# Subject matrices fetched by indirect DMA, no arithmetic on GpSimd, weight remainders one slice at a time

## The diff under test

Five things change. The 8 x 32 rows of the subject matrices are stored to memory (`mats`), and GpSimd gathers the 128 rows of each tile with one indirect DMA; `select` goes. The rotation tables move from GpSimd to VectorE. The weights are laid out by slices of the hidden width, and all eight remainders are VectorE's: two before the first attention, one at its end, five inside the first MLP group. Values of the new keys are no longer copied into a masked tile (`part_v`); the matmul reads the 32 rows that it needs, and the outputs of even and odd sequences go to two PSUM banks. Tiles 2 and 3 have their queries rotated ahead of the first attention, and some copies move from VectorE to ScalarE.

```diff
+MIX = (0, 1, 4, 5)
 # GpSimd
-            select(1); rope_tables(TCK, ...); select(2); select(3); rope_tables(TCQ, ...)
...
+            def subject(n):
+                g.indirect_dma_start(MSEL[:, n, :], None, mats, bass.IndirectOffsetOnAxis(SIDX[:, n:n + 1], 0)).then_inc(s_msel[n // 2], 16)
...
-            for i in range(NPIECE // 2):
-                rest_piece(i)
+            pool.wait_ge(s_sidx, 1)
+            pool.wait_ge(s_mst, 16)
+            for n in range(SQ):
+                subject(n)
             pool.wait_ge(s_oidx, 1)
+            for k in range(SQ):
+                if k > 0:
+                    for n in range(SQ):
+                        subject(SQ * k + n)
+                old(k)
             pool.wait_ge(s_nidx, 1)
...
-            for k in range(SQ, NQ):
-                old(k)
-                part_v(k - 1)
-                new(k)
+            for k in range(NQ):
+                if k >= SQ:
+                    old(k)
+                new(k)
 # ScalarE
+            act.dma_start(mats.rearrange("(h p) c -> p h c", p=P), MALL[:]).then_inc(s_mst, 16)
...
-            high_piece(NPIECE - 2)
-            high_piece(NPIECE - 1)
+                if p in (3, 5):
+                    high_piece(NF - 2 + p // 4)
 # VectorE
             def blocks(p):
-                dve.wait_ge(s_selp, p + 1)
+                dve.wait_ge(s_msel[p], 32)
...
+            rope_tables(TCK, TSK, 1, s_tck)
             keys_rotated(0)
             blocks(3)
+            keys_rotated(1)
             writers()
-            keys_rotated(1)
...
             rope_q(1)
-            for p in range(3, NPAIR):
+            q_sum(3)
+            rope_q(2)
+            q_sum(4)
+            rope_q(3)
+            for p in range(5, NPAIR):
                 q_sum(p)
-                if p > 3:
-                    rest_piece(p)
             q_inverse(SQ, NQ, 2)
+            rest_piece(0)
+            rest_piece(1)
...
-            rope_q(2)
             normalise(0)
             maxima(1)
-            probs_t(0, True)
-            rope_q(3)
+            probs_t(0, 1)
...
+            rest_piece(2)
...
+                    if S == 1 and i < 3:
+                        rest_piece(4 + i)
 # TensorE
-                wait(pe, s_xt, n - 1)
-                o = PS[:, n % 2, 0:2 * P]
+                wait(pe, s_xt, n - 3)
+                o = PS[:, MIX[n % 4], 0:2 * P]
...
             def keys_t(k):
...
+                wait(pe, s_ot, k - 1 if k in (2, 3, 4) else k if k > 4 else 0)
                 tr(ring(k, 1)[:, 0:P], KV1[u][:, 0:P])
...
             def weigh_v(k):
-                pe.wait_ge(s_pta, 2 * k + 2)
-                pe.wait_ge(s_vm, k + 1)
+                pe.wait_ge(s_pta, k + 1)
+                pe.wait_ge(s_ptb, k + 1)
                 for b in range(QB):
...
+                    bank = ring(k, 1 + b % 2)[:, 0:P].rearrange("p (h c t) -> p h c t", h=2, c=2)
...
+                    if b > 1:
+                        pe.wait_ge(s_avb, (QB - 1) * k + b - 1)
...
+                        m = mm(bank[rows, :, b // 2, :], KV1[u][last, P + HD * g:P + HD * g + HD], PT1[last, g // 2, qs], start=False, stop=True)
```

More of the change, by code:

```diff
@@ L39, with piece @@
 BIG = 280000.0
[L42 to L47, removed]
+W_AG, W_AU, W_F = 0, 2 * P, 4 * P
+F_G, F_U, F_BG, F_BU, F_D, F_AD = 0, 2 * P, 4 * P, 5 * P, 6 * P, 8 * P
+FCOLS = 9 * P
+W_BD = W_F + NF * FCOLS
 WCOLS = W_BD + D
-NPIECE = 8
-PIECE = WCOLS // NPIECE
+def piece(f):
+    return slice(0 if f == 0 else W_F + FCOLS * f, WCOLS if f == NF - 1 else W_F + FCOLS * (f + 1))
 C_ID = 0
@@ L72 @@
 CW = C_T1 + 2
-I_KVT, I_KV, I_OH, I_SUB = 0, NQ, NQ + 1, 2 * NQ + 1
+I_KVT, I_KV, I_OH, I_SUBT, I_SUB = 0, NQ, NQ + 1, 2 * NQ + 1, 3 * NQ + 1
 IW = I_SUB + B
@@ L132, in two_pi_parts, with build @@
     return float(c1), float(c2), float(c3)
-def build(nc, x, small, ints, wqkv, wo, wmlp, kvpool, windows, consts, later, window, pick, out, knew, valid, blocks_of):
+def build(nc, x, small, ints, wqkv, wo, wmlp, kvpool, windows, consts, later, window, pick, out, knew, valid, blocks_of, mats):
     ctx = ExitStack()
@@ L180, in build @@
         X = sb("X", [P, NQ, D])
-        SEL = [sb(f"SEL_{i}", [P, 2, NQ, T]) for i in range(2)]
+        MSEL = sb("MSEL", [P, NQ, T])
         TCK = sb("TCK", [P, NQ, 2, HALF])
         TSK = sb("TSK", [P, NQ, 2, HALF])
-        first_end = at[0] = max(at[0], shared + 28 * 1024 + 1024)
+        first_end = at[0] = max(at[0], shared + 27 * 1024)
         WQKV = sb("WQKV", [P, 2, 4 * P])
@@ L196, in build @@
         W1I = sb("W1I", [P, 2, T])
-        LM = sb("LM", [P, 2, B])
+        SIDX = sb("SIDX", [P, NQ], I32)
         MALL = sb("MALL", [P, 2, T])
@@ L208, in build @@
         KVN = [sb(f"KVN_{i}", [P, 2, KV]) for i in range(3)]
-        late = high_at + 4 * PIECE * (NPIECE - 2)
+        late = high_at + 4 * (W_F + FCOLS * (NF - 2))
         SLOTI = sb("SLOTI", [P, 1], I32)
@@ L247, in build @@
         at[0] = shared
-        QR = [sb(f"QR_{i}", [P, H, HD]) for i in range(2)]
+        QR = [sb(f"QR_{i}", [P, H, HD]) for i in range(SQ)]
         QA = sb("QA", [P, H, HD])
@@ L260, in build @@
         OT = sb("OT", [P, 2, QB, T])
-        V1M = [sb(f"V1M_{i}", [P, QB, P]) for i in range(2)]
         first_end = max(first_end, at[0])
@@ L286, in build @@
         s_xl = [sem(f"s_xl{i}") for i in range(SQ)]
-        s_raw = [sem(f"s_raw{i}") for i in range(NPIECE)]
+        s_raw = [sem(f"s_raw{i}") for i in range(NF)]
         s_row = [sem("s_row0"), sem("s_row1")]
@@ L290, in build @@
             "s_set", "s_idx", "s_widx", "s_tw", "s_arg", "s_trg", "s_tck", "s_tcq"))
[L291 to L294, removed]
+        s_wsub, s_mall, s_mallc, s_mst, s_sidx, s_cj = (sem(n) for n in (
+            "s_wsub", "s_mall", "s_mallc", "s_mst", "s_sidx", "s_cj"))
+        s_bd, s_x2p, s_xt, s_kvp, s_vc, s_sqk, s_ssk, s_rtk, s_rot, s_rs, s_kn = (sem(n) for n in (
+            "s_bd", "s_x2p", "s_xt", "s_kvp", "s_vc", "s_sqk", "s_ssk", "s_rtk", "s_rot", "s_rs", "s_kn"))
+        s_msel = [sem(f"s_msel{i}") for i in range(NPAIR)]
         s_kst = [sem(f"s_kst{i}") for i in range(3)]
@@ L299, in build @@
             "s_qp", "s_qc", "s_sqq", "s_ssq", "s_rtq", "s_riq", "s_qr"))
-        s_wh, s_wrd, s_wrp = sem("s_wh"), sem("s_wrd"), sem("s_wrp")
+        s_wh, s_wr = sem("s_wh"), sem("s_wr")
         s_old = [sem(f"s_old{i}") for i in range(SQ)]
         s_new = [sem(f"s_new{i}") for i in range(SQ)]
-        s_kt, s_kts, s_sc, s_sc3, s_mx, s_ex, s_ri, s_pr, s_ptp, s_pta, s_ptd = (sem(n) for n in (
-            "s_kt", "s_kts", "s_sc", "s_sc3", "s_mx", "s_ex", "s_ri", "s_pr", "s_ptp", "s_pta", "s_ptd"))
-        s_vm, s_av, s_ot, s_wo, s_x3 = (sem(n) for n in ("s_vm", "s_av", "s_ot", "s_wo", "s_x3"))
+        s_kt, s_kts, s_sc, s_sc3, s_mx, s_ex, s_ri, s_pr, s_ptp, s_pta, s_ptb, s_ptd = (sem(n) for n in (
+            "s_kt", "s_kts", "s_sc", "s_sc3", "s_mx", "s_ex", "s_ri", "s_pr", "s_ptp", "s_pta", "s_ptb", "s_ptd"))
+        s_avb, s_av, s_ot, s_wo, s_x3 = (sem(n) for n in ("s_avb", "s_av", "s_ot", "s_wo", "s_x3"))
         s_xh, s_xr = sem("s_xh"), sem("s_xr")
@@ L345, in _ @@
                     sp.dma_start(LATER[:].rearrange("p a i w -> p (a i w)"), later).then_inc(s_later, 16)
-            for i in range(NPIECE):
-                cols = slice(PIECE * i, PIECE * i + PIECE)
+            for i in range(NF):
+                cols = piece(i)
                 sp.dma_start(WRAW[:, cols], wmlp[:, cols]).then_inc(s_raw[i], 16)
@@ L421, in new @@
                 g.indirect_dma_start(KV1[k % SQ][:], None, knew, bass.IndirectOffsetOnAxis(NIDX[:, B + k:B + k + 1], 0)).then_inc(s_new[k % SQ], 16)
[L423 to L438, removed]
-            pool.wait_ge(s_oidx, 1)
[L440 to L446, removed]
-            for i in range(NPIECE // 2):
-                rest_piece(i)
+            pool.wait_ge(s_sidx, 1)
+            pool.wait_ge(s_mst, 16)
+            for n in range(SQ):
+                subject(n)
+            pool.wait_ge(s_oidx, 1)
+            for k in range(SQ):
[3 more added lines that the diff above has]
+                old(k)
             pool.wait_ge(s_nidx, 1)
@@ L451, in _ @@
                 pool.wait_ge(s_kst[i], 16 * len(range(i, NPAIR, 3)))
-            new(0)
-            for k in range(1, SQ):
+            for k in range(NQ):
+                if k >= SQ:
+                    old(k)
                 new(k)
-                part_v(k - 1)
-            for k in range(SQ, NQ):
-                old(k)
-                part_v(k - 1)
-                new(k)
-            part_v(NQ - 1)
         @block.scalar
@@ L468, in _ @@
             a.activation(MALL[:], PS[:, 6, 0:2 * T].rearrange("p (h c) -> p h c", h=2), ACT.Copy).then_inc(s_mallc, 1)
+            act.wait_ge(s_mallc, 1)
+            act.dma_start(mats.rearrange("(h p) c -> p h c", p=P), MALL[:]).then_inc(s_mst, 16)
             act.wait_ge(s_arg, 1)
@@ L476, in x_t @@
                 act.wait_ge(s_x2p, n + 1)
```

(144 more changed lines are left out.)

## The computation

```python
x = x + einsum('bct,bcd->bdt', x, W0[subj]) + bias[subj][:, :, None]
x = x + einsum('bct,bcd->bdt', x, W1[subj])
# attention: normalised and rotated q, k; the 32 new keys and values are written into
# paged blocks, and every row sees a window of 128 positions of its sequence
x = x + softmax(q @ k_all.T * SCALE + mask) @ v_all @ Wo.T
# MLP with low-rank adapters (A, B) picked by subject
lin = lambda x, W, A, B: x @ W + (x @ A[subj]) @ B[subj]
x = x + lin(silu(lin(x, Wg, Ag, Bg)) * lin(x, Wu, Au, Bu), Wd, Ad, Bd)
```

## Where the time went without the edit

| what | profiled execution |
|---|---|
| its own time / span of the trace | 469.13 us / 467.3 us |
| TensorE busy | 407.8 us, 87% |
| VectorE busy | 265.2 us, 57% |
| ScalarE busy | 175.9 us, 38% |
| GpSimd busy | 188.5 us, 40% |
| mean granted TensorE clock | 0.94 |
| chain that ended last | TensorE 69%, VectorE 22%, "issue" 4% |
| gather from the pool, issue to landing | 2.8 us (median) |
| TensorE busy, 142 to 467 us | 304.63 of 325 us |

### Its profile

How to read it: one execution, slowest core, us unless ns; L and a number is a source line. 1 busy time by engine, 2 the same in 40 slices (tenths; PEclk the granted TensorE clock), 3 DMA queues, 4 the chain that set the end, 5 groups by cost and what they waited for, 6 DMA issues and landing times.

```text
span 467.3 us, 8264 instructions
## 1 busy us (share of the span) xinstructions
PE 407.8 (87%) x3258; PEld 322.4 (69%) x3258; DVE 265.2 (57%) x521; ACT 175.9 (38%) x503; POOL 188.5 (40%) x176
## 2 busy tenths in 40 slices
PE   2799958846768899999899999989999996999994
PEld 2687746735656677777687777768877775778872
DVE  5839984869863564564663555567456434333332
ACT  2134334754421544434552434436244443221221
POOL 3288820886677753735446264635500000000000
PEclk9998768977976999999999999999999999799999
DMA  8396212111122112112031101203000000000001
GB/s 290 86 369 230 58 64 71 24 26 35 51 67 65 46 37 58 46 27 66 13 105 29 37 21 50 66 7 108 10 11 2 1 2 0 20 26 1 0 0 45
DMA packets 16129, 26.55 MB, mean 57 GB/s; under 512 B 5012, under 2 KB 11372, under 8 KB 16092
## 3 DMA queue, kind: packets, MB, share of 16 engines
q0 software_dynamic: 6944, 12.44, 9.6%
q1 hardware_dynamic: 8780, 12.86, 7.9%
q10 hardware_dynamic: 368, 0.73, 0.5%
HBM read 28.26 MB, written 4.22 MB: 69 GB/s over the span
## 4 chain that ended last, share of the span: by engine, by line
PE 69%; DVE 22%; issue 4%; ACT 3%; DMA 1%; DVEq 0%
PE PS L1312 15%; PE PS L1314 14%; PE PS L1313 14%; PE PS L1134 7%; PE PS L1305 3%; PE PS L1258 3%; DVE PEXP L960 3%; PE PS L1181 2%; PE PS L1296 2%; DVE KVN L816 2%; PE PS L1298 2%; PE PS L1249 1%; PE PS L1168 1%; PE PS L1193 1%; DVE PR L961 1%
## 5 line engine op out<-in xcount | busy, mean ns | idle before, releaser
L419 POOL DMA_INDIRECT KV<-k_new,NIDX x64 | 67.6, 1056 | 43.4 <-DMA k_new<-KVN 20.1
L411 POOL DMA_INDIRECT KV<-in_kvpool,OIDX x64 | 63.2, 987 | 22.2 <-issue 18.7
L1312 PE MATMUL PS<-XH,WH 128*128 128x512 f32 x144 | 61.3, 426 | 2.2 <-DVE XR L980 1.5
L999 DVE SCALAR_TENSOR_TENSOR GA<-TH,PS 128x512 f32<-128x512 f32 x32 | 22.0, 688 | 68.3 <-ACT TH L582 68.3
L1313 PE MATMUL PS<-XR,WH 128*128 128x512 f32 x144 | 58.4, 406 | 0.0
L1314 PE MATMUL PS<-XH,WR 128*128 128x512 f32 x144 | 58.3, 405 | 0.0
L552 ACT ACTIVATE PEXP<-PS,NMX 128x160 f32<-128x160 f32 x128 | 48.6, 400 | 24.8 <-DVE NMX L949 24.8
L432 POOL TENSOR_TENSOR V1M<-KV,C 128x512 f32<-128x512 f32 x16 | 17.4, 1089 | 81.6 <-PE PS L1298 81.5
L1312 PE MATMUL PS<-HH,WH 128*128 128x512 f32 x96 | 39.6, 412 | 3.7 <-DVE HR L1012 3.6
L582 ACT ACTIVATE TH<-PS 128x512 f32<-128x512 f32 x32 | 19.2, 599 | 62.6 <-PE PS L1314 62.6
L588 ACT ACTIVATE HH<-HF 128x512 fp32r<-128x512 f32 x32 | 20.3, 633 | 57.9 <-DVE HF L1006 57.9
(11 more groups left out here) (193 smaller groups left out, 823.2 us busy)
## 6 DMA issues: line engine op xcount, KB each, us to landing
WRAW<-in_wmlp SPq DMA_DIRECT2D x8, 624.0 KB, 10.8
X<-in_x SPq DMA_DIRECT2D x4, 512.0 KB, 7.1
k_new<-KVN SPq DMA_DIRECT2D x8, 256.0 KB, 2.1
out<-QT SPq DMA_DIRECT2D x8, 256.0 KB, 2.4
KV<-k_new,NIDX POOLq DMA_INDIRECT x80, 2.6
KV<-in_kvpool,OIDX POOLq DMA_INDIRECT x64, 2.8
WQKV<-in_wqkv SPq DMA_DIRECT2D x1, 512.0 KB, 5.6
BROW<-blocks_of ACTq DMA_DIRECT2D x1, 448.0 KB, 6.0
```

Source lines behind the costliest of these rows:

```text
L411: g.indirect_dma_start(KV0[k % SQ][:, j, :], None, kvpool, bass.IndirectOffsetOnAxis(OIDX[:, QB * k + j:QB * k + j + 1], 0)).then_inc(s_ol ...
L419: g.indirect_dma_start(KV0[k % SQ][:, j, :], None, knew, bass.IndirectOffsetOnAxis(NIDX[:, QB * k + j:QB * k + j + 1], 0), bounds_check=NT ...
L999: v.scalar_tensor_tensor(GA[:], TH[:], 1.0, PS[:, 0, :], ALU.add, ALU.mult).then_inc(s_ga, 1)
L1312: mm(o, wh, high, start=start, stop=False)
```

## On the chip

The kernel now needs 3.8% more time.

The changed kernel takes 486.42 us (median of 4 runs, 484.12 to 488.84) where the kernel before takes 469.13 us (median of 4, 466.74 to 472.3): a ratio of 1.038, with a 95% interval of 1.0324 to 1.0435. It is slower by some 17 us; 458 us was forecast.

A forecast was written before the change was run, and what follows sets the result against it. It took waits through VectorE and short TensorE stages to bound the kernel until about 152 us, then a nearly always busy TensorE. 467.7 - 5 - 6 + 1 = 458 us, range 448 to 467.

The forecast's parts named there:

- Later ... 1 us lost.: After the first attention: five 1.45 us weight pieces fall into VectorE's slack; next-key transposes wait for ScalarE's head copy; 1 us lost.
- up to 0.1 us a tile: Transposing the next keys waits for the head copy on ScalarE: up to 0.1 us for each of 12 tiles.
- Between 82 and 142 us ... about 6 us gained.: First attention: two rotations (3.0, 1.7 us) leave VectorE's chain, 1.45 us weight pieces leave query sums, less two rotations added.
- I book 5 us gained.: Front to 66 us: some 15 us of VectorE stretching beside GpSimd goes, partly lost to gather waits and TensorE's rate.
- about 31: Front: the third pair waits for its gathered matrices until about 31 us, some 8 us longer than before.
- about 21 us: Front: twelve matrix and sixteen pool gathers start here, take 35 us, last matrices there near 58 us.
- The strongest way to the other side: Late gathers hold TensorE slow through eight pairs, front 6 us later, head-copy wait 0.5 us a tile: 473 us; slower overall 0.09.

## Afterwards

### Why the prediction was wrong

The main cause of the loss is one step that the forecast did not price at all: the values of the last keys are weighed by products that take 32 rows of TensorE, and these stand between products that take 128 rows. A tile has eight groups of such products, alternating in height. A group takes about 0.245 us where it took 0.11 us, so each of the seven steps from one height to the other costs about 0.135 us at the higher clock level, and a tile's weighing takes 1.97 us and not 1.03 us.

Three kernels show it. With those products alone put back to 128 rows, the changed kernel took 466.89 us and not 486.42 us, level with the kernel before (ratio 0.9986, interval 0.9946 to 1.0025); that kernel leaves out that each sequence weighs its own new values alone. The banks, the strided outputs and TensorE's wait on its own products stayed in it, so they are not the cause. With the 32-row products, and the wait that goes with them, put into the kernel before and nothing else changed, it took 486.07 us where it takes 467.67 us. And with the same products sorted by height, so that one such step is left between them and not seven, the changed kernel took 471.81 us.

The Trainium skill states the rule, in "TensorEngine Tiling (Array Packing)", Key Properties: "Changing tiling mode (not just tile) drains the TensorE". The traces agree that each change costs time, and add the price; what TensorE does in that time they do not show.

Point by point:

- "Later ... 1 us lost." This is the step that failed. From about 152 us on the attention of later tiles is woven into the MLP, and the forecast took that part for safe: it saw only VectorE work that has slack and a short wait. That part grew by 12.8 us, 12 tiles at 1.05 us. TensorE was busy for 304.63 of the last 325 us before the change, so work that is added there is added to the end. The diff showed the new 32-row products; the forecast priced only the wait for the copy of the heads, and put the products at nothing without a reason.
- The transposes of the next keys now wait for ScalarE's copy of the heads. That was forecast at up to 0.1 us a tile and measured 0.14 us (the transposes went from 0.91 to 1.05 us). That mechanism was right, and small. The remainder pieces that VectorE has to do there were rightly put at next to nothing: with the products back at 128 rows, two tiles of the first MLP group, where the pieces stand, take 19.42 and 19.51 us, where they took 19.29 and 19.30 us, the wait for the copy included.
- "Between 82 and 142 us ... about 6 us gained." The stretch between the first query product and the first MLP product grew by 2.47 us. Part of the forecast was right: with the products at full height it takes 64.36 us, 1.6 us less than before. The steps between heights took that and more, 4.1 us: the granted clock is 0.77 from 75 to 145 us, a mix of TensorE's two levels (1.2 and 2.4 GHz), and in a tile at the lower one a group takes 0.37 us and not 0.21 us. Of the 6 us, some 2.5 us show in the chains of waits up to the first normalisation (107.72 - 76.80 = 30.92 us before, 105.00 - 76.56 = 28.44 us after). Three weight pieces of 1.36 us left the chain, but two query rotations of some 1.6 us came in; and where a rotation of 3.0 us left, ScalarE's exponentials (3.13 us) ended last in its place. What became of the rest was not tested.
- The front, up to the queries: "I book 5 us gained." It ended 0.24 us earlier, which is no gain: the same front differs by up to 2.3 us from one profile to another. That GpSimd's arithmetic stretched VectorE's operations was borne out: a scaling of keys that took 8.64 us takes 0.42 us, and three other operations that took 2.49, 2.62 and 2.83 us take 0.48, 0.43 and 0.32 us, some 15 us together. The kernel before with the 32-row products alone, in which GpSimd still subtracts weights, shows that it is the neighbour and not the operation: there GpSimd took 11.16 us for four pieces, and a VectorE product that takes 0.32 us otherwise lasted 11.00 us beside it. The Trainium skill's "GPSIMD Engine Reference", Specifications, says that the two engines share their SBUF interfaces; the numbers agree.
- What took the gain of the front back was a wait: VectorE stood 21.1 us for gathered matrices. The forecast let the third pair's matrices be there at "about 31" us, behind four pool gathers in the queue; VectorE went on at 39.35 us. Two terms were too small. The queue of gathers was to start at about 21 us and started at 27.05 us: the store of the matrices, which the forecast did not list, took 7.51 us and held VectorE for 8.20 us, and so the index tile of the pool gathers came 4.2 us later than before (26.55 and not 22.38 us). And the third pair's second gather, issued at 33.29 us, took about 6 us to VectorE's start, where the first four landed in a median of 2.3 us. The DMA engines moved 380 to 410 GB/s in that stretch, mostly weights; that the loads delayed the gather is likely, but was not tested. With all matrix gathers issued ahead of the pool gathers, the queries began 10.65 us earlier and the kernel took 475.92 us: the gain was there, and the order of one queue held it back.
- The strongest way to the other side was given as gathers that land late behind the weight loads, with TensorE at its slow rate, 473 us. The kernel did become slower and one pair's gathers did land late, and TensorE mixed four of the eight pairs at its slow rate. But this did not make the loss: the front ended no later than before.

The chain of waits of the changed kernel shows where the first late matrix comes from (start, duration, what):

```profile
7.76 1.28 ACT L442
9.04 0.01 issue
9.06 0.23 ACT MALL L442
9.29 0.02 issue
9.31 7.51 DMA subject_mats<-MALL
...
17.58 0.94 POOL MSEL L400
```

The store of 32 KB takes three times the gathers' 2.4 us landing (the median of the DMA view up to 45 us). That it stood behind the large loads of the input is likely, but was not tested.

### What to carry to other kernels

Before a product is cut to fewer rows of TensorE, look at what stands beside it. Here TensorE was the bound engine and paid 0.94 us a tile for the steps between heights, to save a masked copy of 1.1 us that GpSimd had made beside it; sorting the products by height took two thirds of that price away. Read such a price from groups of the same products with and without a neighbour of another shape. And when values come by gathers of one queue, order the queue by who is waited for first, and count the store and the landing ahead of the first one.

### What was not expected of the hardware

That a step between shapes of product costs time could be read in the trace before the change: the first weighing group (128\*32) after a 128\*128 product takes 0.25 us on the chain and the next ones 0.11 us, and the first MLP product (128\*128) after the scores (32\*64) takes 0.43 us, where the next takes 0.23 us. The first of these steps changes the columns and not the rows, so a change of rows is not the only step that costs; the kind of product (fp32r, then float32) changes there as well, and no run separates the two. Among 32-row groups on different rows of TensorE the price is lower: four in a row took 0.74 us, 0.185 us each, with the step into them counted in and two of them behind a wait for their own earlier results.

One operation that looked stretched was not: the comparison that builds the 0/1 matrices of block owners takes 2.75 us for its pair after the change, with GpSimd free of arithmetic, and 2.76 us before.
